# A quarter of the image rows convolved by TensorE with scaled identities, and the row of maxima in the rounded matmul format

## The edit

In each pair, row groups 6 and 7 (image rows 48 to 63) are convolved by TensorE: for each tap, one float32 matmul of the shifted window with an identity scaled by that channel's tap, nine summed in one bank (`ps_c`), then copied with the bias into `conv` by ScalarE. VectorE convolves rows 0 to 31 in two pieces of 16 rows and rows 32 to 47 in two of 8. The linear groups are taken in the order 6, 7, 0 to 5, and have four banks. The clearing transfers begin with the second pair, 24 of a larger size instead of 32. In `fuse` the maxima and the identity of `row` are in the rounded format. Two small weight tiles and `wide` now lie in one tile, `early`, which only changes where they lie.

```diff
+    LIN_BANKS = 4
+
+    PIECES = (((0, 16), (16, 16)), ((32, 8), (40, 8)))
+    CONV_STEPS = 9 * sum(len(pieces) for pieces in PIECES)
+    TAPPED = (6, 7)
+    ORDER = TAPPED + (0, 1, 2, 3, 4, 5)
+    CONVOLVED_BY = (17, 17, 18, 18, 18 + 17, 18 + 18)
...
+            def copy_tapped(q):
+                for i, g in enumerate(TAPPED):
+                    at = q * len(TAPPED) + i
+                    act.wait_ge(tapped, at + 1)
+                    if q >= 2:
+                        act.wait_ge(lin_ready, (q - 2) * GROUPS + i + 1)
+                    nc.scalar.activation(conv[:, q % 2, g * GROUP * P:(g + 1) * GROUP * P], ps_c[:], ACT.Identity,
+                                         bias=vec[:, 4:5]).then_inc(tap_copied, 1)
+
             for q in range(PAIRS):
                 for g in range(GROUPS):
...
-                    scratch.clear(act, d["nothing"], scratch.x[0], k, scratch.X_PARTS[0], scratch.x_cleared[0])
+                    if q:
+                        scratch.clear(act, d["nothing"], scratch.x[0], k - GROUPS, scratch.X_PARTS[0], scratch.x_cleared[0])
+                if q:
+                    copy_tapped(q - 1)
+            copy_tapped(PAIRS - 1)
...
+            def tap_groups(q):
+                for i, g in enumerate(TAPPED):
+                    at = q * len(TAPPED) + i
+                    pe.wait_ge(padded_ready, q * GROUPS + min(GROUPS, g + 2))
+                    if at:
+                        pe.wait_ge(tap_copied, at)
+                    for tap in range(9):
+                        r0 = g * ROWS + tap // 3
+                        mm = nc.tensor.matmul(ps_c[:], tap_eye[:, tap, :],
+                                              padded[:, q % 2, r0:r0 + ROWS, tap % 3:tap % 3 + SIDE],
+                                              start=tap == 0, stop=tap == 8)
+                    mm.then_inc(tapped, 1)
+
             def linear(q):
-                for g in range(GROUPS):
-                    k = q * GROUPS + g
-
-                    part = g * PARTS // GROUPS
-                    pe.wait_ge(conv_step, (q * PARTS + part // 2 * 2) * 9 + 17 + part % 2)
-                    if k >= 2:
-                        pe.wait_ge(lin_used, k - 1)
+                for i, g in enumerate(ORDER):
+                    k = q * GROUPS + i
+                    if g in TAPPED:
+                        pe.wait_ge(tap_copied, q * len(TAPPED) + i + 1)
+                    else:
+                        pe.wait_ge(conv_step, q * CONV_STEPS + CONVOLVED_BY[g])
+                    if k >= LIN_BANKS:
+                        pe.wait_ge(lin_used, k + 1 - LIN_BANKS)
...
             for q in range(PAIRS):
                 if q + 1 < PAIRS:
                     turn(q + 1)
+                tap_groups(q)
                 linear(q)
...
+            dve.wait_ge(eye_in, 16)
+            for tap in range(9):
+                nc.vector.tensor_scalar(tap_eye[:, tap, :], eye[:], taps[:, tap:tap + 1], None, ALU.mult).then_inc(tap_ready, 1)
+
...
             for q in range(PAIRS):
-                convolve(q, (0, 1))
+                convolve(q, PIECES[0])
                 if q:
-                    for g in range(GROUPS // 2, GROUPS):
-                        store(q - 1, g)
-                convolve(q, (2, 3))
-                for g in range(GROUPS // 2):
-                    store(q, g)
+                    for at in range(6, GROUPS):
+                        store(q - 1, at)
+                for at in range(2):
+                    store(q, at)
+                convolve(q, PIECES[1])
+                for at in range(2, 6):
+                    store(q, at)
...
-    X_PARTS, PARTS = (32, 12), 12
+    X_PARTS, PARTS = (24, 12), 12
...
-        maximum = sb("maximum", [P, NT])
+        maximum = sb("maximum", [P, NT], F32R)
+        eye_rounded = sb("eye_rounded", [P, P], F32R)
...
                 for t in range(NT):
-                    mm = nc.tensor.matmul(tops[1][0:1, t * P:(t + 1) * P], maximum[:, t:t + 1], eye[:],
+                    mm = nc.tensor.matmul(tops[1][0:1, t * P:(t + 1) * P], maximum[:, t:t + 1], eye_rounded[:],
                                           start=True, stop=True)
...
+            nc.vector.tensor_copy(eye_rounded[:], eye[:]).then_inc(S["eye_cast"], 1)
```

More of the change, by code:

```diff
@@ L134, in tokenise @@
         ps_t = [ctx.enter_context(nc.psum_tensor(f"ps_t{i}", [P, BANK], F32)) for i in range(2)]
-        ps_l = [ctx.enter_context(nc.psum_tensor(f"ps_l{i}", [P, BANK], F32)) for i in range(2)]
+        ps_l = [ctx.enter_context(nc.psum_tensor(f"ps_l{i}", [P, BANK], F32)) for i in range(LIN_BANKS)]
+        ps_c = ctx.enter_context(nc.psum_tensor("ps_c", [P, BANK], F32))
+        tap_eye = sb("tap_eye", [P, 9, P])
+        tap_ready, tapped, tap_copied = sem("tap_ready"), sem("tapped"), sem("tap_copied")
         ps_w = ctx.enter_context(nc.psum_tensor("ps_w", [P, BANK], F32))
@@ L245, in _ @@
                     if g == 0 and q >= 2:
-                        act.wait_ge(conv_step, (q - 1) * PARTS * 9)
+                        act.wait_ge(conv_step, (q - 1) * CONV_STEPS)
                     nc.scalar.activation(
@@ L278, in turn @@
                     mm.then_inc(turned, 1)
-            def linear(q):
-                for g in range(GROUPS):
-                    k = q * GROUPS + g
-                    part = g * PARTS // GROUPS
-                    pe.wait_ge(conv_step, (q * PARTS + part // 2 * 2) * 9 + 17 + part % 2)
-                    if k >= 2:
-                        pe.wait_ge(lin_used, k - 1)
+            def tap_groups(q):
[10 more added lines that the diff above has]
+                    mm.then_inc(tapped, 1)
+            def linear(q):
+                for i, g in enumerate(ORDER):
[6 more added lines that the diff above has]
+                        pe.wait_ge(lin_used, k + 1 - LIN_BANKS)
                     for j in range(GROUP):
                         t = g * GROUP + j
-                        mm = nc.tensor.matmul(ps_l[k % 2][:, j * P:(j + 1) * P],
+                        mm = nc.tensor.matmul(ps_l[k % LIN_BANKS][:, j * P:(j + 1) * P],
                                               conv[:, q % 2, t * P:(t + 1) * P], lin_both[:],
@@ L296, in _ @@
             pe.wait_ge(lin_c, 3)
+            pe.wait_ge(tap_ready, 9)
             for q in range(PAIRS):
@@ L321, in _, with convolve @@
             nc.vector.tensor_scalar(shift[:], bn[:, 3:4], -1.0, None, ALU.mult).then_inc(bn_c, 1)
+            dve.wait_ge(eye_in, 16)
+            for tap in range(9):
+                nc.vector.tensor_scalar(tap_eye[:, tap, :], eye[:], taps[:, tap:tap + 1], None, ALU.mult).then_inc(tap_ready, 1)
             taken = [0]
-            def convolve(q, parts):
+            def convolve(q, pieces):
                 for k in range(9):
[L328 to L331, removed]
+                    for r0, n in pieces:
+                        acc = conv[:, q % 2, r0 * SIDE:(r0 + n) * SIDE].rearrange("p (r w) -> p r w", w=SIDE)
                         window = padded[:, q % 2, r0 + k // 3:r0 + k // 3 + n, k % 3:k % 3 + SIDE]
@@ L335, in convolve @@
                             dve.wait_ge(padded_ready, q * GROUPS + min(GROUPS, (r0 + n) // ROWS + 1))
-                            if q >= 2 and part == 0:
+                            if q >= 2 and r0 == 0:
                                 dve.wait_ge(lin_ready, (q - 1) * GROUPS)
@@ L344, in convolve, with store @@
                         ins.then_inc(conv_step, 1)
-            def store(q, g):
-                k = q * GROUPS + g
+            def store(q, at):
+                k, g = q * GROUPS + at, ORDER[at]
                 dve.wait_ge(lin_ready, k + 1)
@@ L354, in store @@
                         residual[:, t0:t0 + GROUP, :],
-                        ps_l[k % 2][:, :].rearrange("p (t i c) -> p i t c", t=GROUP, i=2)[:, i],
+                        ps_l[k % LIN_BANKS][:, :].rearrange("p (t i c) -> p i t c", t=GROUP, i=2)[:, i],
                         lin_bias[:, i:i + 1, :].broadcast_to([P, GROUP, CH]), ALU.add)
@@ L390, in sb @@
             return ctx.enter_context(nc.sbuf_tensor(name, shape, F32))
-        self.wq2 = sb("wq2", [CH, 2, CH])
+        self.early = sb("early", [P, 4 * CH + EXPERTS])
+        self.wq2 = self.early[0:CH, 0:2 * CH].rearrange("e (a j) -> e a j", a=2)
         self.wkb = sb("wkb", [CH, CH + 1])
@@ L395, in __init__ @@
         self.wv = sb("wv", [CH, CH])
-        self.wvd = sb("wvd", [CH, 2, CH])
+        self.wvd = self.early[0:CH, 2 * CH:4 * CH].rearrange("e (a j) -> e a j", a=2)
         self.w_value = sb("w_value", [P, CH + 1])
@@ L549, in fuse @@
         count = sb("count", [P, 1, EXPERTS])
-        wide = sb("wide", [P, EXPERTS * LIMIT_BLOCKS])
+        wide = weights.early[:, 0:EXPERTS * LIMIT_BLOCKS]
         blocks_of = sb("blocks_of", [P, 1, EXPERTS])
@@ L597, in fuse @@
         names = ("wave_in", "wave_high", "wave_low", "wave_cast", "waves_kept", "set_a", "set_b", "set_c", "w_mm", "half_set",
```

(7 more changed lines are left out.)

## The program it belongs to

```python
xn = x * scale[None, :, None, None] + shift[None, :, None, None]
y = lax.conv_general_dilated(xn, conv_w, window_strides=(1, 1), padding='SAME', feature_group_count=C, ...) + conv_b[None, :, None, None]
y = jnp.transpose(y.reshape(B, C, H * W), (0, 2, 1))
h = jnp.einsum('bnc,dc->bnd', y, lin_w) + lin_b
h = jnp.concatenate([h, txt], axis=1)
...
attn = jnp.einsum('bse,bte->bst', Q, K) / sqrt_d
...
scores = jax.nn.softmax(attn + bias[None, :, :], axis=-1)
return jnp.einsum('bst,bte->bse', scores, V)
...
# then the layer norm, the gate, two of 16 experts for each token, and a second layer norm
```

## Where the time went without the edit

| what | value |
|---|---|
| time, median of 3 runs | 3869.16 us (3867.73 to 3869.77) |
| profiled execution | 3870.23 us, span 3868.2 us |
| PE busy | 3443.1 us (89%) |
| DVE busy | 2714.0 us (70%) |
| ACT busy | 2195.4 us (57%) |
| POOL busy | 1503.3 us (39%) |
| granted TensorE clock by slices of 96.7 us | 6658999999999999999999999999999999999555 |
| GB/s in the first five slices | 219 226 117 101 158 |
| start of `fuse` (first matmul after the barrier) | 260.23 us |

### Its profile

One profiled execution on the slowest core, in us unless ns is written; L12 is line 12 of the kernel. 1 busy time (PEld: TensorE's weight loads), 2 busy tenths in 40 slices (PEclk: granted clock), 3 DMA queues, 4 the chain that ended last, 5 costly groups with the idle time before them and its releaser, 6 DMA issues.

```text
span 3868.2 us, 67692 instructions
## 1 busy us (share of the span) xinstructions
PE 3443.1 (89%) x19831; PEld 2513.8 (65%) x19831; DVE 2714.0 (70%) x8359; ACT 2195.4 (57%) x5364; POOL 1503.3 (39%) x1788
## 2 busy tenths in 40 slices
PE   2329999999999999999999999999999999999550
PEld 1225666677777777777777777677777777777450
DVE  6866677676667777777777777777777777676344
ACT  1124555556556666666666666666666665666342
POOL 0010222222123544445454444445444453434557
PEclk6658999999999999999999999999999999999555
DMA  6633454333332222222222222222222222333351
GB/s 219 226 117 101 158 162 145 106 100 111 95 112 59 71 72 70 60 66 74 71 57 71 72 73 64 67 67 74 68 63 72 67 74 57 83 81 81 106 148 35
DMA packets 275367, 355.27 MB, mean 92 GB/s; under 512 B 91900, under 2 KB 256268, under 8 KB 273164
## 3 DMA queue, kind: packets, MB, share of 16 engines
q1 hardware_dynamic: 232952, 251.75, 23.4%
q0 software_dynamic: 33792, 51.97, 5.0%
q10 hardware_dynamic: 8256, 47.22, 3.2%
HBM read 278.60 MB, written 185.43 MB: 120 GB/s over the span
## 4 chain that ended last, share of the span: by engine, by line
PE 82%; DVE 4%; issue 2%; POOL 2%; ACT 1%; DMA 1%; SPq 0%; ACTq 0%; DVEq 0%; POOLq 0%
PE turned L1244 26%; PE tops L1211 15%; PE scores L1234 12%; PE scores L1235 12%; PE ps_block L1305 4%; PE ps_block L1296 2%; PE ps_block L1288 2%; PE tops L1253 2%; DVE maxima L1498 2%; PE tops L1218 2%; PE turned L1190 1%; PE turned L1185 1%; POOL probs L961 1%; POOL fetched L961 1%; PE turned L1260 1%
## 5 line engine op out<-in xcount | busy, mean ns | idle before, releaser
L1001 ACT ACTIVATE probs<-scores 128x384 f32<-128x384 f32 x2904 | 1363.4, 490 | 895.5 <-PE scores L1235 823.0
L1498 DVE TENSOR_REDUCE maxima<-tops 128x1 f32<-128x512 f32 x2112 | 1379.7, 686 | 536.1 <-PE tops L1211 515.3
L1234 PE MATMUL scores<-query,keys 100*128 100x384 f32 x2904 | 1025.1, 353 | 1.3
L1244 PE MATMUL turned<-probs,values 128*64 128x384 f32 x5808 | 1023.2, 491 | 0.0
L1211 PE MATMUL tops<-keys,next_q 100*128 100x512 f32 (+1 forms) x2376 | 970.5, 422 | 18.9 <-DVE maxima L1498 17.3
L1235 PE MATMUL scores<-query,keys 128*128 128x384 f32 x2904 | 986.2, 340 | 0.0
L895 POOL DMA_INDIRECT expert_rows<-split,places x528 | 517.3, 980 | 872.9 <-DVE split L1537 687.9
L1244 PEld LDWEIGHTS turned<-probs,values 128*64 128x64 f32 x5808 | 405.5, 137 | 471.7 <-issue 420.3
L1235 PEld LDWEIGHTS scores<-query,keys 128*128 128x128 f32 x2904 | 548.7, 189 | 101.2 <-issue 0.3
L1234 PEld LDWEIGHTS scores<-query,keys 100*128 100x128 f32 x2904 | 552.7, 190 | 26.9 <-issue 17.1
L1211 PEld LDWEIGHTS tops<-keys,next_q 100*128 100x128 f32 x2376 | 440.0, 191 | 151.6 <-DVE maxima L1498 77.4
(11 more groups left out here) (175 smaller groups left out, 3888.0 us busy)
## 6 DMA issues: line engine op xcount, KB each, us to landing
w_in<-expert_weights SPq DMA_DIRECT2D x336, 192.5 KB
rows_in<-expert_rows SPq DMA_DIRECT2D x336, 128.0 KB
expert_out<-rows_out SPq DMA_DIRECT2D x384, 64.0 KB
keys<-expert_weights ACTq DMA_DIRECT2D x48, 192.5 KB, 3.2
expert_rows<-split,places POOLq DMA_INDIRECT x528
out<-result SPq DMA_DIRECT2D x88, 96.0 KB, 2.2
fetched<-expert_out,places POOLq DMA_INDIRECT x456
probs<-expert_rows SPq DMA_DIRECT2D x48, 128.0 KB, 2.7
```

The lines of the kernel that those rows point to most:

```text
L1001: nc.scalar.activation(probs[:, i, :], scores[t % SCORES][:, 0:CHUNK], ACT.Exp).then_inc(S["p_done"], 1)
L1234: nc.tensor.matmul(to, keys1[0:E1, cols], query1[0:E1, at], start=True, stop=False)
L1244: mm = nc.tensor.matmul(acc[i * CH:(i + 1) * CH, 0:CHUNK], values[:, p, t, :], probs[:, t % P_SLOTS, :], start=(u == 0), stop=(t >= TILES ...
L1498: ins = nc.vector.tensor_reduce(maxima[:, t, j:j + 1], tops[k % 2][:, :], AX.X, ALU.max)
```

## A guess before measuring

VectorE was taken to set the tokenising stage's end, then the expert weights to hold it at about 235 us. 3869 - 25 (that stage) - 9 (row of maxima) = 3835 us, range 3812 to 3857.

## On the chip

New time over old: 0.9881, so faster.

The changed kernel takes 3823.47 us (median of 4 runs, 3820.51 to 3825.33) where the kernel before took 3869.15 us beside it: 45.7 us less, ratio 0.9881 with a 95% interval of 0.9867 to 0.9895. The profiled execution took 3820.51 us with a span of 3818.6 us.

What follows compares the result with a forecast made beforehand.

Steps and rivals of the forecast that it cites:

- the first term: Tokenising stage: 25 us gained, as the expert weights' chain was expected to hold its end at about 235 us.
- VectorE sets the end of the first stage: Tokenising stage before: VectorE's convolution 161.0 + 15.8 us, linear stores 23.6, waits for TensorE 26.2, 20 at the start.
- its convolution gets 41 us shorter: VectorE, tokenising stage: a quarter of image rows leaves, 512-element pieces cost little over half of 1333 ns; 136 us, 41 less.
- TensorE's tap matmuls take 1.0 us each, 18 us a pair: Tokenising stage: 18 fp32 matmuls of 512 columns per image pair, about 1.0 us each at full clock, twice at half.
- The strongest way to slower: TensorE at half clock in the tokenising stage: taps 36 us a pair, a pair 65, kernel near 3885 us; slower 0.07.
- four banks remove most of 26 us of waits: Tokenising stage: four linear banks instead of two should remove most of VectorE's 26 us of waits for TensorE.
- some 14 us for the first: Tokenising stage: the first pair must also wait some 14 us for the second pair's input.
- VectorE ends near 222 us: Tokenising stage: VectorE would end near 222 us instead of 260.
- four equal rounds of 48 us: Each pair a loop of transposes 8 to 12 us, taps and copies 20, linear and stores 5, short pieces 13; before 57.
- holds the expert weights and with them the stage at about 235 us: Tokenising stage's end: clearing has the same bytes and starts later; last expert store, landing at 237 before, holds about 235.
- the start: Tokenising stage before: 20 us of VectorE's time placed at the start of the stage.
- the row saves only 0.1 us of each step: Row of maxima, 88 steps: 0.82 to about 0.4 us, but projection waits for ScalarE's sum; 0.1 us a step, 9 us.

## Afterwards

### Why the prediction was right, and where it was not

The forecast was 3835 us, 34 us less, within 3812 to 3857, as a sum of 25 us from the first stage and 9 us from the row of maxima. Measured were 3823.47 us, 45.7 us less. The way and the range held; the first term was mis-sized.

The main cause of the measured gain is that the clearing transfers were moved out of the way of the image loads, together with the convolution work taken off VectorE. With the clearing put back to the first pair and all else as changed, the kernel took 3855.7 us, so 32.2 of the 45.7 us were lost again. With the later clearing as the only change to the kernel before, it took 3848.85 us, 20.3 us less. With the row in plain float32 in the changed kernel it took 3832.52 us, so the row is worth 9.0 us. Taps and banks without the later clearing are then worth 3869.15 - 3855.7 - 9.0 = 4.4 us, taking the row's 9.0 as the same there, and with it 3848.85 - 3832.52 = 16.3 us. The sum is 20.3 for the clearing by itself, 9.0 for the row, 4.4 for taps and banks by themselves, and some 12 that taps and clearing give only together. The intervals of these times reach 4 to 7 us to each side, so the 4.4 by itself is not clear of zero. The ends of the first stage agree with it: taps and banks moved it from 260.23 to 256.00 us with the early clearing, and from 236.80 to 221.34 us with the later one.

Step by step:

- That VectorE sets the end of the first stage, and that its convolution gets 41 us shorter: right, 176.8 us became 136.6. The half-size piece took 743 ns where the full one takes 1330, "a little over half" as forecast.
- That TensorE's tap matmuls take 1.0 us each, 18 us a pair, at full clock: right, 0.88 us each and 16.7 us a pair with the copy between. The strongest way to slower, that TensorE stays at half clock there, did not happen: the granted clock was 1.00, the upper of its two levels (2.4 GHz), in all four stretches of taps (34.9 to 52.0, 93.6 to 111.0, 141.8 to 158.4 and 176.9 to 193.6 us), and over the first two slices of 96 us it rose from 0.6 and 0.6 to 0.8 and 0.8.
- That four banks remove most of 26 us of waits: wrong in size. The changed kernel with two banks is only 4.75 us slower. The stores' waits did not fall, they rose from 26.2 to 39.2 us, since the taps, in front of the linear groups, made the first store of a pair wait for the next pair's input: 15.3 us in the first pair and 20.9 in the second. The forecast had some 14 us for the first and put them down to the input alone; TensorE stood only 7.5 us for it, so about half of that wait is TensorE's own transposes and taps. The second, with 16.0 us for input, was not in the forecast.
- That VectorE ends near 222 us: 218.3 was measured, but this is partly luck. The forecast took four equal rounds of 48 us behind the start. Measured were 59.2 us from the second pair's transposes on TensorE to the third's (27.21 to 86.42, with the 16.0 us of waiting that the forecast had at nothing), 48.5 to the fourth's, 42.0 to the last pair's taps and 41.4 from there to VectorE's end: the wait that was left out and the two short rounds at the end nearly cancel.
- That the clearing, later but with the same bytes, holds the expert weights and with them the stage at about 235 us: this is the step that failed. The expert weights did end the stage: their last store was issued at 215.07 us, and the stage was over at 221.3, 3 us after VectorE's end. But it was not the clearing that held them. Its last transfer was issued at 142 us instead of 179, and from 177 to 200 us the transfer engines were busy 3% of the time. The first store went at 200.58 us instead of 215.70, when GpSimd had its part ready, and this part waited for ScalarE, whose copy of the last pair's taps, at 193.65 us, stands in front of its work on the weights. So the taps themselves set this chain. The forecast took the clearing as a cost for what comes behind it and gave it nothing for what comes ahead of it. The profile before had the sign: SyncE needed 35.42 us to issue the second pair's load beside the clearing (5.69 us without), TensorE stood 30.55 us for the last quarter of the first pair, and VectorE 12.44 us behind it. The forecast put the 20.0 us of waits for padded images down to "the start", and 12.4 of them lay at 49.5 us, in the middle of the first pair.
- When the clearing does hold the expert weights: with the clearing moved behind the third pair's input too, VectorE ended at 199.4 us, and the first expert store, issued at 181.65 us, took 24.4 us beside the clearing instead of 6.0; the stage ended at 221.28 us and the kernel took 3823.66 us, the same as the changed kernel. So what VectorE ended earlier by that move, 19 us, was given back whole in the store behind the clearing.
- That the row saves only 0.1 us of each step although it gets 0.4 us shorter: right. It went from 0.82 to 0.34 us, the projection behind it waited 0.51 us for ScalarE's sum instead of 0.22, and ScalarE's sum took the row's place on the chain of waits. 9.0 us of 88 steps were measured, 9 forecast.

How image loads and clearing share the transfer engines is told here by times alone: two loads were issued in 5.69 us without the clearing and 35.42 us beside it. The Trainium skill, "DMA: Bandwidth & Descriptors", section "Queues, rings and completion order", says that each transfer engine takes turns between the queues that have work, a packet at a time; a load that has to take turns with clearing on ScalarE's queue agrees with these times, but no run here shows the single packets. Their mean sizes are on the profile: in the first 262 us of the kernel before, the clearing's queue moved 37.75 MB in 1344 packets, 28 KB each, and SyncE's queue 14.32 MB in 28035, 0.5 KB each. That this makes the load's share small fits the factor of six, but was not tested.

Open stays what the first pair's wait of 15.3 us would be worth by itself. It was there in every kernel with taps, and no run took it away. Nor did a run let ScalarE prepare the expert weights ahead of its last tap copies; VectorE's end at 218.3 us leaves at most 3 us to that.

### What to carry to other kernels

Before work is moved from a busy engine, look whether its waits end with a transfer, and which bulk transfer, wanted only later, runs beside it: here moving that alone gave 20 us, and without it the work moved gave about 4, which is not clear of noise. When one engine's work is cut, take the next chain's end from the trace (here the expert weights, stored at about 237 us where VectorE ended at 260) and what releases each of its steps, and ask of everything the change moves in time both what it now delays and what it now lets pass. An instruction that got 0.48 us shorter gave 0.1 us, as the next one soon waited for another operand.

### What the runs showed that was not expected

VectorE slowed while GpSimd worked on the first image's statistics, in the kernel before and in the changed one alike. The third pair's convolution in the changed kernel:

```profile
129.61 4.94 DVE L379 TENSOR_SCALAR conv<-padded,taps,vec 128x1024 f32<-128x1024 f32 x2
129.78 4.21 POOL L234 TENSOR_TENSOR centred<-residual,mean 128x2112 f32<-128x2112 f32 x1 [121.66 <-DVE mean L418]
...
134.07 4.04 POOL L238 TENSOR_TENSOR squared<-centred 128x2112 f32<-128x2112 f32 x1
134.46 22.66 DVE L382 SCALAR_TENSOR_TENSOR conv<-padded,taps,conv 128x1024 f32<-128x1024 f32 x16
```

The same two and sixteen instructions take 1.52 and 19.21 us in the second pair, so 6.9 us more with 8.3 us of GpSimd beside them. The Trainium skill, "SBUF — State Buffer", section "SBUF: two separate sides", says that the two engines share a pair of ports that one instruction holds for its whole length; the 3.4 us lost beside each GpSimd instruction of 4.2 and 4.0 us agree with that. It is the same 6.9 us before and after and so no part of the gain. Beside GpSimd's two subtractions for the expert weights it differed: before, sixteen full-size instructions of VectorE took 21.13 and 21.14 us there instead of 19.22, and after, none was slower, while the first subtraction took 5.07 us instead of 2.18. So 3.8 of the 40 us by which VectorE's convolution became shorter are these two meetings and not the work taken off it.

Moving the clearing behind the third pair's input took 19 us from VectorE's end and nothing from the kernel (3823.66 us beside 3823.47): two chains ended within 3 us of each other, and the move made one earlier and left the other where it was.
